# Second attention of a two-layer block: softmax computed token-major and transposed, in place of a second, transposed set of scores

## The chip, the cores and the metric

The kernel runs as one program on the 8 NeuronCores of one Trainium2 chip. Each core computes one batch element (128 tokens of 128 features) and no core waits for another. The metric is the device time of one execution in microseconds (us), that of the slowest core. A core has five engines with queues of their own, which meet only through semaphores: PE (matrix products), DVE (vector), ACT (scalar functions), POOL (general purpose), SP (which here issues most DMAs).

## The reference, cut to what matters

```python
x = x + L0_xattn(ctx, ctx, layernorm(x), ...)      # 16 heads, no mask
x = x + L0_ffn(layernorm(x), ...)                  # shared and routed experts
# second attention: one head, 120 context keys, masked
Q = layernorm(x) @ Wq + bq;  K = ctx @ Wk + bk;  V = ctx @ Wv + bv
scores = where(mask, Q @ K.T / sqrt(128), -1e9)    # 128 tokens x 120 keys
x = x + softmax(scores) @ V @ Wo + bo
x = x + L1_ffn(layernorm(x), ...)                  # three tree-routed networks q, k, v, then attention of 128x128
```

All inputs are float32. The change lies in the third line pair, the second attention, and in what feeds the layernorm behind it.

## The kernel before, in words

There are no loops over tiles: the whole core's share is one 128x128 tile, and the program is five hand-written instruction lists, one for each engine. The order on each engine is the order of the text, and a `wait_ge` names what an instruction waits for. Two layouts occur: token-major (a token in each partition) and transposed (a feature or a key in each partition). A product of two 128x128 float32 tiles is two passes on PE (`x2` in a row). `warm` products multiply zeros, to keep PE occupied.

Around the second attention the program does this. DVE writes the stream `x2` (L485) and its statistics; POOL takes the power -1/2 (`rstd_of`, L237), which gives `rstd[:, 2]`. PE transposes `x2` (L719) and ACT copies that to `x2T`. PE makes token-major scores `S1` (L723, 128 tokens by 120 keys) and the centred, transposed stream `XC2` (L724). DVE scales the scores by rstd and adds the mask into `s1` (L496). These token-major scores serve one end only: their row maximum `s1max` (L499). The exponential is taken of a second, transposed set of scores: PE spreads rstd over all partitions (`spread(RB2, 2)`), DVE multiplies it into `x2nT` (`normalize(2, RB2)`, L404), PE multiplies the keys with that (L731) and subtracts the maximum by a product with `minusid`, minus the identity (L734); ACT then takes the exponential with the bias `ccol` per key (L373), which gives the transposed probabilities `p1T` with no further step. `ccol` needs a product (L715), a second, transposed load of the mask (`maskT`) and three ACT instructions (L334, L335, L362).

Row sums come from two products: `ones` by `p1T` gives the sums spread over all partitions (`SUMB`, L739), and a 130th column of ones in `vom`, the values, gives them token-major in column 129 of `MIX1` (L741). The output is kept unnormalised: the new stream is sum * x2 + p @ values, transposed in `xcT[3]` (L502, L505) and token-major in `xc[3]` (L509), and the layernorm behind it takes care of the sum, with `sumsq0` = EPS * sum * sum (L508) in its variance (L512). POOL then gives `rstd[:, 3]`, PE spreads it (`spread(RB3, 3)`, L571), DVE makes `x3nT`.

Behind that PE multiplies with the last network's weights: node scores (L752), two groups of "up" products of the raw `xcT[3]` (L747, group `UPS[0]`, then the spread of `rstd[:, 3]`, then `UPS[1]`), four groups of `x3nT`, then the "down" products (L775) and the last attention (L801 to L809). The last attention is made in the way that the change brings to the second one: DVE maximum of token-major scores (L553), ACT exponential with accumulated sums (L392), PE transpose (L805), ACT copy (L394), PE product (L809).

Of the kernel before, what the change touches and what calls it, by code (L numbers as in the profile page):

```python
# [54 lines left out]
P_C, P_V, P_M = 0, 128, 256  # L55
# [3 lines left out]
def build(nc: bass.Bass, x, packx, packk, packb, packc, half, mask, maskT, up0, down0, w1, w2, leafb, out):  # L59
    stack = ExitStack()  # L60
    with stack:
# [3 lines left out]
        def sem(name):  # L65
            return stack.enter_context(nc.semaphore(name))
# [32 lines left out]
        xnT = [None, sb("x1nT", [D, T]), sb("x2nT", [D, T]), sb("x3nT", [D, T])]  # L99
# [18 lines left out]
        voT, vom = sb("voT", [D, S2]), sb("vom", [S2, DM + 1])  # L118
        aqc, x2, x2T = sb("aqc", [128, D]), sb("x2", [T, D]), sb("x2T", [D, T])
        stats2, mv2 = sb("stats2", [T, 6]), sb("mv2", [T, 2])  # L120
        minusid, ones = sb("minusid", [T, T], BF16), sb("ones", [128, T])
        maskT_sb, mscaleT, mnegT, ccol = sb("maskT_sb", [S2, 1], U8), sb("mscaleT", [S2, 1]), sb("mnegT", [S2, 1]), sb("ccol", [S2, 1])
        s1, s1max, p1T = sb("s1", [T, S2]), sb("s1max", [T, 1], BF16), sb("p1T", [S2, T])
# [47 lines left out]
        s_aqp, s_mid1 = sem("centred_wq_psum"), sem("ones_ready")  # L171
        s_cp, s_cpr, s_mk, s_vomp, s_vom = (
            sem("ctx_product"), sem("ctx_product_read"), sem("mask_step"), sem("values_psum"), sem("values_centred"))
        s_as, s_am, s_ax, s_asT, s_ae, s_asb, s_av, s_avT = (
            sem("attn1_scores"), sem("attn1_masked"), sem("attn1_max"), sem("attn1_scoresT"), sem("attn1_exp"), sem("attn1_sum_spread"),
            sem("attn1_out"), sem("attn1_outT"))
        s_maskT, s_mT, s_ccol, s_mid, s_st, s_ss0, s_rs3 = (
            sem("maskT_loaded"), sem("maskT_step"), sem("bias_column"), sem("minus_identity"), sem("stream_scaled"),
            sem("eps_scaled"), sem("sum_reciprocal"))
# [16 lines left out]
        XT2, S1, RB2, S1T, XC2 = bank[0], bank[2], bank[3], bank[4], bank[1]  # L196
# [16 lines left out]
        def _(sp):  # L213
# [10 lines left out]
            sp.dma_start(maskT_sb[:, :], maskT).then_inc(s_maskT, 16)  # L224
# [8 lines left out]
        def _(pool):  # L233
# [26 lines left out]
            def slots(pad):  # L260
# [12 lines left out]

            pool.wait_ge(s_zeros, 3)
            pool.affine_select(minusid[:, :], minusid[:, :], [[-1, T]], ALU.not_equal, -1.0, base=0, channel_multiplier=1
                               ).then_inc(s_mid, 1)
# [39 lines left out]
        def _(act):  # L316
# [82 lines left out]
        def _(dve):  # L399
            def normalize(i, RB):  # L400

                dve.wait_ge(s_xcT, i)
                dve.wait_ge(s_rb, i)
                dve.tensor_tensor(xnT[i][:, :], (x2T if i == 2 else xcT[i])[:, :], RB[:, 0:T], ALU.mult).then_inc(s_xn, 1)  # L404
# [4 lines left out]
            dve.memset(minusid[:, :], 0.0).then_inc(s_zeros, 1)  # L409
            dve.memset(ones[:, :], 1.0).then_inc(s_mid1, 1)  # L410
            dve.memset(vom[:, DM:DM + 1], 1.0).then_inc(s_mid1, 1)
# [96 lines left out]
            dve.tensor_scalar(sumsq0[:, :], MIX1[:, DM:DM + 1], MIX1[:, DM:DM + 1], EPS, ALU.mult, ALU.mult).then_inc(s_ss0, 1)  # L508
            dve.scalar_tensor_tensor(xc[3][:, :], xc[2][:, :], MIX1[:, DM:DM + 1], MIX1[:, 0:DM], ALU.mult, ALU.add).then_inc(s_xc, 1)  # L509
# [4 lines left out]
            dve.reciprocal(rsum3[:, :], MIX1[:, DM:DM + 1]).then_inc(s_rs3, 1)  # L514
# [47 lines left out]
        def _(pe):  # L562
# [152 lines left out]
            pe.matmul(CTXP[0:S2, P_C:P_C + 1], kT1[:, :], pc[:, C_BQ:C_BQ + 1], start=True, stop=True).then_inc(s_cp, 1)  # L715
# [21 lines left out]
            pe.wait_ge(s_mid1, 2)  # L737
            pe.wait_ge(s_ae, 1)
# [94 lines left out]
def _layout(a):  # L833
# [48 lines left out]
    return cores  # L882


ORDER = ("x", "packx", "packk", "packb", "packc", "half", "mask", "maskT", "up0", "down0", "w1", "w2", "leafb")


# [14 lines left out]
```

## Time and profile before

| what | value |
|---|---|
| time, median of 3 runs | 46.19 us (46.09 to 46.52) |
| the profiled execution's own time | 46.5 us |
| its span on the slowest core (core 1) | 44.8 us; the eight cores 43.0 to 44.8 us |
| busy on core 1 | PE 38.9 us (87%), DVE 23.5, POOL 19.1, ACT 18.5 |
| chain that ended last | PE 77%, DVE 6%, DMA 5%, issue 2%, ACT 2%, POOL 1% |
| stretch from `x2` to the first product of the last network (L485 to L752) | 23.50 to 28.49 us |
| weights w1 and w2 | 1536 KB each, landed 14.2 us after issue at 7.27 and 7.99 us |

The span is the time from the first to the last instruction of one core; the time of an execution is longer by what lies before and after it. The chain is followed back from the last instruction, at each step to what released it. Rows of the trace give start, duration, engine, line and the tiles (out<-in); a bracket tells how long the engine had been idle and what released it. PE's rows come twice: PEld is the load of the stationary operand, PE the product.

### The profile page before, as it was taken

What the parts mean: (1) busy time and instruction counts of PE and PEld (TensorE: products, weight loads), DVE (VectorE), ACT (ScalarE), POOL (GpSimd) and SP (SyncE); (2) the same over time, 40 slices, a digit from 0 to 9 for tenths busy, and PEclk for the clock granted to TensorE, in tenths of its full rate; (3) what the DMA queues carried; (4) which work ended last, traced back from release to release, by engine and by line L of the source; (5) the groups of instructions that cost most, each with busy time, mean ns of one, the idle gap of its engine ahead of it and who ended that gap; (6) DMA issues with size and microseconds to landing.
All of it is one profiled execution on the core that took longest, in us unless ns stands there. A gap on an engine that the chain in (4) does not pass through costs nothing.

```text
span 44.8 us, 983 instructions; the slowest of 8 cores (43.0 to 44.8 us)
## 1 busy us (share of the span) xinstructions
PE 38.9 (87%) x359; PEld 31.7 (71%) x359; DVE 23.5 (52%) x70; ACT 18.5 (41%) x55; POOL 19.1 (43%) x42
## 2 busy tenths in 40 slices
PE   1956999999999999999997987999999999999400
PEld 1206997558696868989992736489799999996200
DVE  1913842039702572596928341917899694941020
ACT  0920222000929925769966222000361999105200
POOL 3782097199899801329200920080018099300000
PEclk9999999999999999999999999999999999999996
DMA  0262899989469999999520000000000000000001
GB/s 0 50 126 26 209 241 242 298 251 310 107 178 377 362 340 322 340 384 340 220 81 0 0 7 0 0 0 0 0 7 0 0 0 0 0 0 0 15 3 55
DMA packets 2012, 5.48 MB, mean 122 GB/s; under 512 B 599, under 2 KB 1367, under 8 KB 1751
## 3 DMA queue, kind: packets, MB, share of 16 engines
q1 hardware_dynamic: 1863, 5.34, 39.5%
q10 hardware_dynamic: 144, 0.07, 0.6%
q8 instruction: 3, 0.05, 0.4%
q14 instruction: 2, 0.02, 0.1%
HBM read 5.35 MB, written 0.07 MB: 121 GB/s over the span
## 4 chain that ended last, share of the span: by engine, by line
PE 77%; DVE 6%; DMA 5%; issue 2%; ACT 2%; POOL 1%; DVEq 0%
PE bank L747 13%; PE bank L775 12%; PE bank L566 6%; DMA px<-in_packx 5%; PE bank L680 5%; PE bank L598 5%; PE bank L576 4%; PE bank L709 4%; PE bank L590 2%; PE bank L583 2%; PE bank L620 2%; PE bank L571 1%; POOL rstd L237 1%; DVE wqrow L413 1%; PE bank L627 1%
## 5 line engine op out<-in xcount | busy, mean ns | idle before, releaser
L566 PE MATMUL bank<-zero 128*128 128x128 f16 (+1 forms) x37 | 6.8, 325 | 1.0 <-DVE zero L406 1.0
L313 POOL TENSOR_TENSOR hid<-biased,taken 128x512 f32<-128x512 f32 x3 | 3.9, 1295 | 4.3 <-ACT biased L383 4.3
L237 POOL TENSOR_TENSOR rstd<-ve,minushalf 128x1 f32<-128x1 f32 x3 | 1.7, 568 | 8.5 <-DVE ve L512 3.3
L566 PEld LDWEIGHTS bank<-zero 128*128 128x128 f16 x37 | 3.9, 131 | 1.7 <-DVE zero L406 1.0
L383 ACT ACTIVATE biased<-bank,pc 128x128 f32<-128x128 f32 x8 | 2.3, 368 | 6.2 <-PE bank L747 6.2
L327 ACT ACTIVATE probT<-bank 120x512 f32<-120x512 f32 x4 | 2.2, 597 | 5.1 <-PE bank L590 5.1
L747 PE MATMUL bank<-x3nT,w_sb 128*128 128x128 f32 x32 | 4.2, 280 | 0.0
L747 PEld LDWEIGHTS bank<-x3nT,w_sb 128*128 128x128 f32 x32 | 3.8, 192 | 0.1
L775 PE MATMUL bank<-hid,w_sb 128*128 128x128 f32 x32 | 3.8, 277 | 0.0
L775 PEld LDWEIGHTS bank<-hid,w_sb 128*128 128x128 f32 x32 | 3.7, 192 | 0.0
L431 DVE TENSOR_REDUCE negmax<-bank 128x4 bf16<-128x480 f32 x4 | 2.4, 650 | 1.9 <-PE bank L576 1.9
L383 ACT ACTIVATE biased<-scaled,pc 128x128 f32<-128x128 f32 x8 | 2.4, 406 | 0.0
L775 PE MATMUL bank<-w_sb,hid 128*128 128x128 f32 x16 | 2.3, 276 | 0.0
L541 DVE SCALAR_TENSOR_TENSOR hid<-biased,taken 128x512 f32<-128x512 f32 x2 | 2.2, 1092 | 0.1
L747 PE MATMUL bank<-x3cT,w_sb 128*128 128x128 f32 x16 | 2.2, 281 | 0.0
L747 PEld LDWEIGHTS bank<-x3cT,w_sb 128*128 128x128 f32 x16 | 2.0, 194 | 0.2 <-issue 0.2
L709 PE MATMUL bank<-down_sb,gated 128*128 128x128 f32 x16 | 2.1, 281 | 0.0
L775 PEld LDWEIGHTS bank<-w_sb,hid 128*128 128x128 f32 x16 | 2.0, 191 | 0.0
L583 PEld LDWEIGHTS bank<-xqn,ctxpad 32*120 32x120 f32 x32 | 1.4, 223 | 0.9 <-issue 0.9
L576 PE MATMUL bank<-ctxpad,xq 32*128 32x480 f32 x8 | 2.0, 1083 | 0.0
L680 PE MATMUL bank<-x1nT,up_sb 128*128 128x128 f32 x14 | 1.9, 282 | 0.0
L709 PEld LDWEIGHTS bank<-down_sb,gated 128*128 128x128 f32 x16 | 1.9, 191 | 0.0
(210 smaller groups left out, 86.7 us busy)
## 6 DMA issues: line engine op xcount, KB each, us to landing
w_sb<-in_w SPq DMA_DIRECT2D x2, 1536.0 KB, 14.2
up_sb<-in_up SPq DMA_DIRECT2D x1, 576.0 KB, 6.3
down_sb<-in_down SPq DMA_DIRECT2D x1, 576.0 KB, 8.3
pc<-in_packc SPq DMA_DIRECT2D x1, 301.5 KB, 4.0
pb<-in_packb SPq DMA_DIRECT2D x1, 193.0 KB, 3.1
leafb_sb<-in_leafb SPq DMA_DIRECT2D x1, 192.0 KB, 4.6
half_sb<-in_half SPq DMA_DIRECT2D x1, 96.0 KB, 8.2
px<-in_packx ACTq DMA_DIRECT2D x1, 72.5 KB, 2.4
```

What stands on the lines that cost most here:

```text
L313: pool.tensor_tensor(hid[:, 4 * g:4 * g + 4, :], biased[:, 4 * g:4 * g + 4, :], taken_of(g), ALU.mult).then_inc(s_hp, 1)
L327: act.activation(probT[:, j, :], SCT[j][0:S2, :], ACT.Exp, scale=SCALE).then_inc(s_p, 1)
L383: last = act.activation(biased[:, k, :], src, ACT.Relu, bias=pc[:, C_B1 + k:C_B1 + k + 1])
L431: dve.tensor_reduce(negmax[:, j, :], SC[j][:, 0:PER * S2].rearrange("t (p k) -> t p k", k=S2), AX.X, ALU.max, negate=True).then_inc(s_nm, 1)
L566: pe.matmul(where[:, 0:cols], zero[:, :].broadcast_to([128, 128]), zero[:, :].broadcast_to([128, cols]), start=True, stop=True, skip_group ...
L576: pe.matmul(SC[j][:, 0:PER * S2], xq[32 * j:32 * j + 32, :], ctxpad[32 * j:32 * j + 32, :, :].rearrange("d p k -> d (p k)"), start=True, s ...
L583: pe.matmul(SCT[j][0:S2, p * T:(p + 1) * T], ctxpad[32 * j:32 * j + 32, p, :], xqn[32 * j:32 * j + 32, :], start=(p == 0), stop=False, til ...
L598: last = pe.matmul(dst[32 * p:32 * p + 32, 0:T], pad[:, at:at + 32], probT[:, j, p * T:(p + 1) * T], start=(j == 0), stop=(j == GROUPS - 1 ...
L680: last = pe.matmul(UP[i][:, (c - c0) * T:(c - c0 + 1) * T], up0_sb[:, c * 128:(c + 1) * 128], src[:, :], start=True, stop=True)
L709: last = pe.matmul(Y1[:, 0:D], gated[:, c, :], down0_sb[:, c, :], start=(i == 0 and c == c0), stop=(c == GATED - 1), skip_group_check=True)
L747: last = pe.matmul(fup(g)[:, i * T:(i + 1) * T], w1_sb[:, c * 128:(c + 1) * 128], src[:, :], start=True, stop=True)
L775: return pe.matmul(FACC[net][:, 0:128], *((w, act) if net < 2 else (act, w)), start=start, stop=stop)
```

## The change

The exponential is taken of the token-major scores: `s1max` is now the negated maximum in float32, ACT's exponential (`p1`, L358 of the changed kernel) takes it as bias and accumulates the row sums `p1sum` as a by-product. PE then transposes `p1` and, as a transpose of a broadcast column, spreads `p1sum` into `SUMB`; ACT copies the transposed probabilities to `p1T`. The transposed scores go, and with them the spread of `rstd[:, 2]`, `normalize(2, RB2)`, the product with `minusid`, `ccol` with its product and its three ACT instructions, the load `maskT` (DMA on SP's queue), the tiles `minusid` and `ones`, and the column of ones in `vom`. `sumsq0`, `xc[3]` and `rsum3` now read `p1sum` from SBUF where they read column 129 of `MIX1` in PSUM, and `sumsq0` comes ahead of `streamT` on DVE. Where one `warm` product stood behind L734, two stand behind the product for `vom`.

```diff
             act.activation(aqc[:, :], CVO_P[:, 256:256 + D], ACT.Copy).then_inc(s_cpr, 1)
-            act.wait_ge(s_maskT, 16)
-            act.activation(mscaleT[:, :], maskT_sb[:, :], ACT.Copy, scale=SCALE).then_inc(s_mT, 1)
-            act.activation(mnegT[:, :], maskT_sb[:, :], ACT.Copy, scale=-NEG, bias=NEG).then_inc(s_mT, 1)
...
-            act.wait_ge(s_mT, 2)
-            act.wait_ge(s_cp, 6)
-            act.activation(ccol[:, :], CTXP[0:S2, P_C:P_C + 1], ACT.Identity, scale=mscaleT[:, :], bias=mnegT[:, :]
-                           ).then_inc(s_ccol, 1)
+            act.wait_ge(s_cp, 5)
...
-            act.activation(vom[:, 0:DM], CTXP[0:S2, P_M:P_M + DM], ACT.Copy).then_inc(s_vom, 1)
-            act.wait_ge(s_asT, 1)
-            act.wait_ge(s_ccol, 1)
-            act.activation(p1T[:, :], S1T[0:S2, 0:T], ACT.Exp, bias=ccol[:, :]).then_inc(s_ae, 1)
+            act.activation(vom[:, :], CTXP[0:S2, P_M:P_M + DM], ACT.Copy).then_inc(s_vom, 1)
+            act.wait_ge(s_ax, 1)
+            act.activation(p1[:, :], s1[:, :], ACT.Exp, bias=s1max[:, :], accum_out=p1sum[:, :]).then_inc(s_ae, 1)
+            act.wait_ge(s_apT, 1)
+            act.activation(p1T[:, :], P1T_P[0:S2, 0:T], ACT.Copy).then_inc(s_p1T, 1)
...
             dve.scalar_tensor_tensor(s1[:, :], S1[:, 0:S2], rstd[:, 2:3], cmask[:, :], ALU.mult, ALU.add).then_inc(s_am, 1)
-            normalize(2, RB2)
             dve.wait_ge(s_am, 1)
-            dve.tensor_reduce(s1max[:, :], s1[:, :], AX.X, ALU.max).then_inc(s_ax, 1)
+            dve.tensor_reduce(s1max[:, :], s1[:, :], AX.X, ALU.max, negate=True).then_inc(s_ax, 1)
+            dve.wait_ge(s_ae, 1)
+            dve.tensor_scalar(sumsq0[:, :], p1sum[:, :], p1sum[:, :], EPS, ALU.mult, ALU.mult).then_inc(s_ss0, 1)
...
-            dve.tensor_scalar(sumsq0[:, :], MIX1[:, DM:DM + 1], MIX1[:, DM:DM + 1], EPS, ALU.mult, ALU.mult).then_inc(s_ss0, 1)
-            dve.scalar_tensor_tensor(xc[3][:, :], xc[2][:, :], MIX1[:, DM:DM + 1], MIX1[:, 0:DM], ALU.mult, ALU.add).then_inc(s_xc, 1)
+            dve.scalar_tensor_tensor(xc[3][:, :], xc[2][:, :], p1sum[:, :], MIX1[:, 0:DM], ALU.mult, ALU.add).then_inc(s_xc, 1)
...
-            pe.matmul(CTXP[0:S2, P_C:P_C + 1], kT1[:, :], pc[:, C_BQ:C_BQ + 1], start=True, stop=True).then_inc(s_cp, 1)
...
-            pe.wait_ge(s_r, 2)
-            spread(RB2, 2).then_inc(s_rb, 1)
-            pe.wait_ge(s_ccol, 1)
             pe.wait_ge(s_cpr, 6)
             pe.matmul(CTXP[0:S2, P_M:P_M + DM], voT[:, :], cen[:, :], start=True, stop=True).then_inc(s_vomp, 1)
-            pe.wait_ge(s_xn, 2)
-            pe.matmul(S1T[0:S2, 0:T], aKm[:, :], xnT[2][:, :], start=True, stop=False)
-            pe.wait_ge(s_ax, 1)
-            pe.wait_ge(s_mid, 1)
-            pe.matmul(S1T[0:S2, 0:T], s1max[:, 0:1].broadcast_to([T, S2]), minusid[:, :], start=False, stop=True).then_inc(s_asT, 1)
-            warm(1, WARM2)
+            warm(2, WARM2)
+            pe.wait_ge(s_ae, 1)
+            pe.transpose(P1T_P[0:S2, 0:T], p1[:, :], ident[:, :]).then_inc(s_apT, 1)
+            pe.transpose(SUMB[:, 0:T], p1sum[:, 0:1].broadcast_to([T, 128]), ident[:, :]).then_inc(s_asb, 1)
             pe.wait_ge(s_vom, 1)
-            pe.wait_ge(s_mid1, 2)
-            pe.wait_ge(s_ae, 1)
-            pe.matmul(SUMB[:, 0:T], ones[0:S2, :], p1T[:, :], start=True, stop=True).then_inc(s_asb, 1)
+            pe.wait_ge(s_p1T, 1)
             pe.matmul(MIXT[:, 0:T], vom[:, 0:D], p1T[:, :], start=True, stop=True).then_inc(s_avT, 1)
-            pe.matmul(MIX1[:, 0:DM + 1], p1T[:, :], vom[:, :], start=True, stop=True).then_inc(s_av, 1)
+            pe.matmul(MIX1[:, 0:DM], p1T[:, :], vom[:, :], start=True, stop=True).then_inc(s_av, 1)
```

How the lists stand around the second attention, PE first, from the transpose of `x2` to the first product of the last network. Before:

```order
L719 MATMUL bank<-ident,x 128x128 [waits stream,x1_and_shared]
L566 MATMUL bank<-zero 128x512
L723 MATMUL bank<-aKm,x2T 128x120 [waits mask_step,streamT]
L724 MATMUL bank<-x2T,cen 128x128
L571 MATMUL bank<-ident,rstd 128x128 [waits rstd]
L729 MATMUL bank<-cen,voT 120x129 [waits ctx_product_read,bias_column]
L731 MATMUL bank<-x2nT,aKm 120x128 [waits xnT]
L734 MATMUL bank<-minusid,s1max 120x128 [waits minus_identity,attn1_max]
L566 MATMUL bank<-zero 128x512
L739 MATMUL bank<-p1T,ones 128x128 [waits attn1_exp,ones_ready,values_centred]
L740 MATMUL bank<-p1T,vom 128x128
L741 MATMUL bank<-vom,p1T 128x130
```

With the change, the same stretch of PE's list:

```order
L702 MATMUL bank<-ident,x 128x128 [waits stream,x1_and_shared]
L550 MATMUL bank<-zero 128x512
L706 MATMUL bank<-aKm,x2T 128x120 [waits mask_step,streamT]
L707 MATMUL bank<-x2T,cen 128x128
L709 MATMUL bank<-cen,voT 120x129 [waits ctx_product_read]
L550 MATMUL bank<-zero 128x512 x2
L712 MATMUL bank<-ident,p 120x128 [waits attn1_exp]
L713 MATMUL bank<-ident,p1sum 128x128
L716 MATMUL bank<-p1T,vom 128x128 [waits attn1_pT,values_centred]
L717 MATMUL bank<-vom,p1T 128x129
```

Between the product for `vom` and the mix, four products that waited for POOL, for DVE twice and for ACT are gone; two transposes that wait for ACT's exponential stand there, and the mix waits for ACT's copy. On DVE, from `s1` to the sum of squares, before:

```order
L496 SCALAR_TENSOR_TENSOR s<-bank,rstd,cmask 128x120 [waits mask_step,rstd,attn1_scores]
L404 TENSOR_TENSOR x2nT<-x2T,bank 128x128 [waits rstd_spread,streamT]
L499 TENSOR_REDUCE s1max<-s 128x1 [waits attn1_masked]
L502 TENSOR_TENSOR streamT<-x2cT,bank 128x128 [waits x2_centredT,attn1_sum_spread]
L505 TENSOR_TENSOR x3cT<-bank,streamT 128x128 [waits attn1_outT,stream_scaled]
L508 TENSOR_SCALAR sumsq<-bank 128x1 [waits x2_centred,attn1_out]
L509 SCALAR_TENSOR_TENSOR x3c<-x2c,bank 128x129
L512 ISA square,ve<-x3c,sumsq 128x128 [waits eps_scaled,stream]
```

And with the change:

```order
L480 SCALAR_TENSOR_TENSOR s<-bank,rstd,cmask 128x120 [waits mask_step,rstd,attn1_scores]
L482 TENSOR_REDUCE s1max<-s 128x1 [waits attn1_masked]
L484 TENSOR_SCALAR sumsq<-p1sum 128x1 [waits attn1_exp]
L487 TENSOR_TENSOR streamT<-x2cT,bank 128x128 [waits x2_centredT,attn1_sum_spread]
L490 TENSOR_TENSOR x3cT<-bank,streamT 128x128 [waits attn1_outT,stream_scaled]
L493 SCALAR_TENSOR_TENSOR x3c<-x2c,p1sum,bank 128x129 [waits x2_centred,attn1_out]
L496 ISA square,ve<-x3c,sumsq 128x128 [waits eps_scaled,stream]
```

The maximum now follows `s1` directly, and the small instruction for `sumsq0` moved from behind the mix to ahead of it.

## Rows read from the trace of the kernel before

**Rows 1.** The page's first line: span and instructions.
```profile
span 44.8 us, 983 instructions; the slowest of 8 cores (43.0 to 44.8 us)
```

**Rows 2.** Chain that ended last, core 1, second attention: start us, us, what.
```profile
25.32 0.34 DVE s L496
25.71 0.30 DVE x2nT L404
26.05 0.48 PE bank L731 x2
26.53 0.26 PE bank L734
...
26.81 0.38 ACT p1T L373
27.19 0.14 issue
27.33 0.46 PE bank L739 x2
...
28.91 1.09 PE bank L747 x8
```

**Rows 3.** Timeline of core 1, 25.2 to 26.5: start us, us, engine, instruction [idle before].
```profile
25.23 0.60 POOL L303 TENSOR_SCALAR x2c<-x,mv 128x128 f32<-128x128 f32 x1
25.81 0.18 POOL L304 TENSOR_TENSOR x2c<-mv,x1s 128x1 f32<-128x1 f32 x1
26.17 0.28 DVE L499 TENSOR_REDUCE s1max<-s 128x1 bf16<-128x120 f32 x1 [0.17 <-issue]
```

**Rows 4.** Timeline of core 1, 39.9 to 41.5, the last attention.
```profile
40.00 0.29 DVE L553 TENSOR_REDUCE smax<-bank 128x1 f32<-128x128 f32 x1 [0.64 <-PE bank L801]
40.33 0.37 ACT L392 ACTIVATE p<-bank,smax 128x128 f32<-128x128 f32 x1 [2.16 <-DVE smax L553]
40.59 0.19 ACT L392 ACTIVATION_READ_ACCUMULATOR p<-bank,smax 128x1 f32 x1
...
40.84 0.33 PE L805 MATMUL bank<-ident,p 128*128 128x128 f32 x1
...
41.20 0.28 ACT L394 ACTIVATE p2T<-bank 128x128 f32<-128x128 f32 x1 [0.42 <-PE bank L805]
```

**Rows 5.** The page's costliest groups: busy us, mean ns of one | idle before.
```profile
L383 ACT ACTIVATE biased<-scaled,pc 128x128 f32<-128x128 f32 x8 | 2.4, 406 | 0.0
```

**Rows 6.** Timeline of core 1, 27.8 to 30.4, behind the mix.
```profile
27.82 0.29 DVE L502 TENSOR_TENSOR streamT<-x2cT,bank 128x128 f32<-128x128 f32 x1 [1.37 <-PE bank L739]
...
28.14 0.29 DVE L505 TENSOR_TENSOR x3cT<-bank,streamT 128x128 f32<-128x128 f32 x1
28.35 0.21 DVE L508 TENSOR_SCALAR sumsq<-bank 128x1 f32<-128x1 f32 x1
28.48 0.34 DVE L509 SCALAR_TENSOR_TENSOR x3c<-x2c,bank 128x129 f32<-128x129 f32 x1
...
28.84 0.97 PEld L747 LDWEIGHTS bank<-x3cT,w_sb 128*128 128x128 f32 x8 [0.19 <-issue]
...
29.30 0.57 POOL L237 TENSOR_TENSOR rstd<-ve,minushalf 128x1 f32<-128x1 f32 x1 [3.31 <-DVE ve L512]
...
29.92 0.32 PE L571 MATMUL bank<-ident,rstd 128*128 128x128 f32 x1
...
30.35 0.29 DVE L404 TENSOR_TENSOR x3nT<-x3cT,bank 128x128 f32<-128x128 f32 x1 [1.05 <-PE bank L571]
```

**Rows 7.** Timeline of core 1, where removed start-up and ACT work stood.
```profile
3.19 0.53 DVE L413 COPY wqrow<-px 128x128 f32<-128x128 f32 x1 [0.94 <-DMA px<-in_packx]
...
17.23 0.28 ACT L338 ACTIVATE square<-bank 128x129 f32<-128x129 f32 x1 [0.21 <-PE bank L666]
```

**Rows 8.** Chain that ended last, core 1: zero products of 128 columns, early and later.
```profile
5.00 0.85 PE bank L566 x8
...
16.52 0.17 PE bank L566 x3
```

More of the change, by code:

```diff
@@ L54, with build @@
 C_END = C_B1 + NETS * CH
-P_C, P_V, P_M = 0, 128, 256
+P_V, P_M = 128, 256
 H_END = NETS * 128
-def build(nc: bass.Bass, x, packx, packk, packb, packc, half, mask, maskT, up0, down0, w1, w2, leafb, out):
+def build(nc: bass.Bass, x, packx, packk, packb, packc, half, mask, up0, down0, w1, w2, leafb, out):
     stack = ExitStack()
@@ L98, in build @@
         xcT = [None] + [sb(f"x{i}cT", [D, T]) for i in (1, 2, 3)]
-        xnT = [None, sb("x1nT", [D, T]), sb("x2nT", [D, T]), sb("x3nT", [D, T])]
+        xnT = [None, sb("x1nT", [D, T]), None, sb("x3nT", [D, T])]
         square, ve = sb("square", [T, DM]), sb("ve", [T, 4])
@@ L117, in build @@
         aKm, cmask0, cmask = sb("aKm", [D, S2]), sb("cmask0", [T, S2]), sb("cmask", [T, S2])
-        voT, vom = sb("voT", [D, S2]), sb("vom", [S2, DM + 1])
+        voT, vom = sb("voT", [D, S2]), sb("vom", [S2, DM])
         aqc, x2, x2T = sb("aqc", [128, D]), sb("x2", [T, D]), sb("x2T", [D, T])
         stats2, mv2 = sb("stats2", [T, 6]), sb("mv2", [T, 2])
-        minusid, ones = sb("minusid", [T, T], BF16), sb("ones", [128, T])
-        maskT_sb, mscaleT, mnegT, ccol = sb("maskT_sb", [S2, 1], U8), sb("mscaleT", [S2, 1]), sb("mnegT", [S2, 1]), sb("ccol", [S2, 1])
-        s1, s1max, p1T = sb("s1", [T, S2]), sb("s1max", [T, 1], BF16), sb("p1T", [S2, T])
+        s1, s1max, p1, p1T = sb("s1", [T, S2]), sb("s1max", [T, 1]), sb("p1", [T, S2]), sb("p1T", [S2, T])
+        p1sum = sb("p1sum", [T, 1])
         streamT, sumsq0, rsum3 = sb("streamT", [D, T]), sb("sumsq0", [T, 1]), sb("rsum3", [T, 1])
@@ L169, in build @@
         s_mraw, s_rb1, s_mscaled = sem("moe_raw_up"), sem("rstd1_taken"), sem("moe_raw_scaled")
-        s_aqp, s_mid1 = sem("centred_wq_psum"), sem("ones_ready")
+        s_aqp = sem("centred_wq_psum")
         s_cp, s_cpr, s_mk, s_vomp, s_vom = (
             sem("ctx_product"), sem("ctx_product_read"), sem("mask_step"), sem("values_psum"), sem("values_centred"))
[L174 to L179, printed above, removed]
+        s_as, s_am, s_ax, s_ae, s_apT, s_p1T, s_asb, s_av, s_avT = (
+            sem("attn1_scores"), sem("attn1_masked"), sem("attn1_max"), sem("attn1_exp"), sem("attn1_pT_psum"), sem("attn1_pT"),
+            sem("attn1_sum_spread"), sem("attn1_out"), sem("attn1_outT"))
+        s_st, s_ss0, s_rs3 = sem("stream_scaled"), sem("eps_scaled"), sem("sum_reciprocal")
         s_node = sem("nodes_scaled")
@@ L223, in _ @@
             sp.dma_start(mask_sb[:, :], mask.broadcast_to([128, S2])).then_inc(s_mask, 16)
-            sp.dma_start(maskT_sb[:, :], maskT).then_inc(s_maskT, 16)
             sp.dma_start(half_sb[:, :], half).then_inc(s_half, 16)
@@ L402, in normalize @@
                 dve.wait_ge(s_xcT, i)
-                dve.wait_ge(s_rb, i)
-                dve.tensor_tensor(xnT[i][:, :], (x2T if i == 2 else xcT[i])[:, :], RB[:, 0:T], ALU.mult).then_inc(s_xn, 1)
+                dve.wait_ge(s_rb, 1 if i == 1 else 2)
+                dve.tensor_tensor(xnT[i][:, :], xcT[i][:, :], RB[:, 0:T], ALU.mult).then_inc(s_xn, 1)
             dve.memset(zero[:, :], 0.0).then_inc(s_zero, 1)
@@ L513, in _ @@
                                      ve[:, 3:4]).then_inc(s_ve, 1)
-            dve.reciprocal(rsum3[:, :], MIX1[:, DM:DM + 1]).then_inc(s_rs3, 1)
+            dve.reciprocal(rsum3[:, :], p1sum[:, :]).then_inc(s_rs3, 1)
             normalize(3, RB3)
@@ L756, in _ @@
             up_products(UPS[1], xcT[3]).then_inc(s_raw, 1)
-            pe.wait_ge(s_xn, 3)
+            pe.wait_ge(s_xn, 2)
             def ffn_up(g):
@@ L878, in _layout @@
         own = {"x": np.ascontiguousarray(f["x"][b]), "packx": np.ascontiguousarray(packx), "packk": np.ascontiguousarray(packk), "packb": packb,
-               "mask": np.ascontiguousarray(f["mask_BxS2_bk0"][b][None]),
-               "maskT": np.ascontiguousarray(f["mask_BxS2_bk0"][b][:, None])}
+               "mask": np.ascontiguousarray(f["mask_BxS2_bk0"][b][None])}
         cores.append({**own, **shared})
     return cores
-ORDER = ("x", "packx", "packk", "packb", "packc", "half", "mask", "maskT", "up0", "down0", "w1", "w2", "leafb")
+ORDER = ("x", "packx", "packk", "packb", "packc", "half", "mask", "up0", "down0", "w1", "w2", "leafb")
 def kernel(**inputs):
```

8 lines of the change are left out of this document (1 added, 7 removed).

## The prediction

> **What bounds the kernel now.** I read the page first: one core's span is 44.8 us and the slowest of eight ends the execution [rows 1]. All sums below are made on that execution, 46.5 us with what lies around the span; it is 0.31 above the median of 46.19, inside the spread of the three runs. Then I read the chain of waits from end to end, and in it the second attention [rows 2]: one instruction after another on changing engines, from the scaled scores (`s`, 25.32 to 25.66) by x2nT, two products, the exponential and a sum product to the last network's products. Nothing there is throughput; the stretch costs what its hand-overs and latencies cost. From 28.91 on the chain is PE alone, almost to the last attention, so what the stretch gives or takes, the end should get in full. The timelines then give what the chain leaves out: DVE's maximum and what POOL does meanwhile [rows 3], the last attention, which already works as the second will [rows 4], and the branch behind the mix that fetches the last rstd [rows 6].
>
> **What costs nothing.** The removed memsets stood ahead of `wqrow`, which had been waiting 0.94 for a DMA [rows 7]: no gain while that load comes last. The two ACT instructions on the transposed mask stood ahead of `square`, which still waited 0.21 for PE [rows 7]: none. `ccol` and its product go from a stretch that the chain passes on DVE and POOL (statistics, power -1/2); x2T waits for PE's transpose as before. POOL's removed select ran early, ahead of work that waits for a load; if that cover went, it would be a gain. The load `maskT` leaves SP's queue, so half, w1 and w2 are issued sooner. The chain waits for none of them; were one late, issuing it sooner helps.
>
> **The removed path.** From the end of `s`, 25.66, to the start of x3cT, 28.14 [rows 6]: 2.48. In it lie x2nT, the product L731, L734 (which waited for `s1max`, ready at 26.45), the exponential, a hand-over of 0.14, the sum product of 0.46, and streamT of 0.29 [rows 2, 3, 6].
>
> **The path that replaces it**, step by step from the end of `s`:
> - Hand-over on DVE 0.03 (streamT ends 28.11, x3cT starts 28.14 [rows 6]) and the maximum 0.28 [rows 3]. The negation and the float32 result I cost at nothing: smax in the last attention has both, 0.29 for 128 elements [rows 4].
> - Exponential and accumulated sums. In the last attention the maximum ends at 40.29 and the read of the accumulator at 40.78 [rows 4]: 0.49. That exponential reads PSUM, the new one SBUF; an ACT instruction of 128 elements from SBUF takes 0.406 [rows 5] against 0.37 [rows 4]. Ends 0.49 and 0.53; I take 0.53, as the source is the nearer likeness.
> - Hand-over to PE 0.06 (40.78 to 40.84), and from the start of the transpose to the start of ACT's copy 0.36 (40.84 to 41.20) [rows 4]. Both warm products should be over by then: the product ahead of them no longer stands behind the spread of rstd, and 512 columns take 0.23 at the rate of the later zero products (384 in 0.17 [rows 8]); were they late, the transpose would wait for what is left of one.
> - The copy 0.28 [rows 4].
> - Hand-over from ACT to PE's mix 0.14, the product 0.46, as for the sum product now [rows 2]. The values wait for no one new: `vom` is copied just ahead of the exponential.
> - x3cT behind the mix. streamT is done before, as the spread sums come from a transpose right behind the other. The hand-over from PE to DVE is 0.03 at streamT (27.79 to 27.82 [rows 2, 6]) and 0.11 at x3nT (30.24 to 30.35 [rows 6]); x3cT has two waits as x3nT has, so 0.09, nearer to that.
>
> Sum: 0.03 + 0.28 + 0.53 + 0.06 + 0.36 + 0.28 + 0.14 + 0.46 + 0.09 = 2.23. x3cT starts 0.25 sooner.
>
> **The branch behind the mix.** The eight loads of the first up-group start at 28.84 and take 0.97 together [rows 6]; at about 0.11 apart, the next load could start at 29.73. It is the spread of the last rstd, and that starts at 29.92, 0.05 behind POOL's power, 29.30 to 29.87 [rows 6]. So PE, which the chain shows busy there, in truth waits up to 0.19 for a branch over x3cT, sumsq0, x3c, sum of squares and POOL. The change takes sumsq0 out of it: x3c started 0.13 behind sumsq0 [rows 6], now it can start where sumsq0 did. The branch gets 0.13 shorter. Of the wait that is a gain between 0 (PE's pipeline covers it) and 0.13; I take 0.10, since the loads, which order the pipeline, stand still. What comes next there is PE itself; x3nT is ready at 30.64, before its load's turn.
>
> **Sum**: 0.25 + 0.10 = 0.35 sooner, 46.15 for the profiled execution; scaled to the median, 46.19 x 46.15 / 46.5 = **45.84 us**, 0.75% less. With the open ends (exponential 0.04, hand-over 0.06, branch 0.10 down and 0.03 up) the gain is 0.23 to 0.44.
>
> **Where a rule and a row disagree.** `s1max` waits for `s` alone and could have followed x2nT with no gap or even overlapped it, as sumsq0 starts 0.08 before x3cT has ended [rows 6]. It started 0.17 after x2nT's end (26.00), an idle that nothing in the profile explains [rows 2, 3]. It also started 0.18 after POOL's two writes of x2c were over (25.99) [rows 3]. On all of that the rows cannot tell whether DVE's reduction had been held by POOL. The Trainium skill ("SBUF — State Buffer", section "Who interferes with whom") says that on trn2 a tensor_reduce never contends with GpSimd for the shared port pair. By that rule POOL is not the cause and the sum stays as it is; without it the sum is that of the first rival. No row here shows a reduction from SBUF without POOL beside it and behind a long instruction.
>
> **Rivals.**
> 1. *The maximum starts when it did, not sooner.* If what held `s1max` to 26.17 is POOL's writing (which starts with rstd, as `s` does), it holds it again: 26.17 instead of 25.69, 0.48 late. Then 0.35 - 0.48 = 0.13 slower: 46.63 there, 46.32 at the median. It decides from a delay of 0.35 on; less than that leaves a gain. For it: the 0.18 behind POOL. Against it: `s` and x2nT ran beside the same POOL instruction without a gap [rows 2, 3]. Chance 17%.
> 2. *The gap belongs to a place in DVE's list.* If DVE stalls at that count of instructions whatever stands there, the five that went from ahead of it (three memsets, one wait, one multiply) move the stall to x3cT or near it. Ahead of x3cT it would start when streamT is issued and be hidden by the wait for the mix, or come behind that wait and cost its 0.17 to 0.25 (26.17 less 25.92, the start with the usual overlap). In the costly form 0.35 - 0.25 = 0.10 of gain is left: 46.09. For it: no row gives another cause. Against it: DVE waits long just there. Chance of the costly form 14%. The Trainium skill ("Runtime: NRT & Kernel Launch", section "Instruction fetch mechanics") has each engine refill its instructions in blocks, the crossing costing one DMA tail-bump, mostly hidden. "Mostly hidden" speaks for the forecast; no row here times such a crossing.
> 3. *PE falls to its lower clock.* The new list leaves PE idle twice for about half a microsecond, before the transposes and before the mix; now the gaps are nearer 0.3 to 0.4. Early in the program eight zero products of 128 columns took 0.85, 0.106 each, which is 128 columns at 1.2 GHz; later three took 0.17, at 2.4 GHz [rows 8]. If the clock fell through the first eight products (1.09 [rows 2]), these alone would cost about 1.1 more, and with the next sixteen about 2.9: 46.9 to 48.7. Against it: PE is busy for most of the stretch in both lists. Chance 4%.
> 4. *Nothing arrives*, because a branch that I took for shorter sets x3cT (streamT, say): 46.2. Chance 3%.
>
> The forecast has the remaining 62%.
>
> **Numbers.** The runs of before spread over 0.43 us, the slowest of eight cores decides, and the cores differ by 1.8 us [rows 1] for reasons that the change does not touch; about 1% (0.46 us) is what a measurement of this kernel can tell from no change. The forecast's own range is 0.23 to 0.44 of gain, 45.75 to 45.96, with 0.2 of such spread on either side 45.55 to 46.15. To hold 8 in 10 the range goes up to the first two rivals, 46.45, and down to 45.5. Faster by over 1% means under 45.73: a quarter of the forecast's cases and little else, 0.19. Slower by over 1% is over 46.65: the clock, and the first rival with bad luck, 0.07. Within 1%: 0.74.
>
> **What would show it.** In the profile of the changed kernel: `s1max` starting 0.03 to 0.05 behind the end of `s` (rival 1: at about 0.5; rival 2: the idle is found before x3cT); 0.5 from the maximum's end to the end of the accumulator's read; 0.36 from the start of the first transpose to the start of the copy; x3cT about 2.2 behind `s`, not 2.48; the last rstd's spread with its load directly behind the eight up-loads, and POOL's power ending before it; the same product times (1.09 for eight) after it. The prediction fails if the maximum comes late, if the exponential with its sums takes over 0.8, or if the removed work had held something up outside this stretch, such as the start-up loads.

## The result and the profile after

The changed kernel takes **47.45 us** (median of 4 executions, 46.70 to 48.16) beside 46.14 for the kernel before (46.04 to 46.52): slower clear of the noise, with a ratio of 1.020 (95% interval 1.013 to 1.027); whether by a full 2% is open. The forecast was 45.84 and its range ended at 46.45. Ratios here and below leave out executions in which one die ran slower than the other at a lower clock, or which took over 1.5% longer than the fastest of their kernel; medians are over all.

The execution that was profiled is the best of the four, 46.7 us. Its first line, on the slowest core:

```profile
span 44.5 us, 960 instructions; the slowest of 8 cores (43.0 to 44.5 us)
```

That core's span is 0.3 us *shorter* than before [rows 1], and the execution 0.2 us longer. What lies outside the longest span is 2.2 us here and was 1.7 before. A reader who looks at the span alone would report a gain.

The chain of waits through the second attention, core 2 (start us, us, what; DVEq is the queue of VectorE waiting on a semaphore):

```profile
25.02 0.35 DVE s L480
25.39 0.29 DVE s1max L482
25.71 0.50 ACT p L358 x2
26.20 0.04 issue
26.25 0.34 PE bank L712
26.61 0.28 ACT p1T L360
26.89 0.14 issue
27.03 0.47 PE bank L716 x2
27.50 0.03 issue
27.53 0.02 DVEq L489
27.55 0.47 issue
28.02 0.30 DVE x3cT L490
28.32 0.04 issue
28.36 0.42 PE bank L728 x2
28.78 1.09 PE bank L723 x8
29.87 0.12 PE bank L555
```

Down to the mix every piece is where the forecast put it: the maximum 0.03 behind `s`, exponential and sums 0.50 (0.53 with the hand-over ahead of them), transpose 0.36 to the copy, copy 0.28, hand-over 0.14, mix 0.47, over at 27.50. Then come DVE's wait for the mix (L489, 0.02) and a piece that the forecast did not have: "issue", 0.47 us, in which DVE waits for nothing that the profile shows, and only then x3cT. From the end of `s` (25.36) to x3cT it is 2.66 us instead of 2.23 as forecast and 2.48 before. Behind it the spread of the last rstd takes 0.12 in the chain where it took 0.25 (30.00 to 30.25 before), as forecast. The timeline of the same stretch shows the two places in question (start us, us, engine, instruction [idle before]):

```profile
24.93 0.61 POOL L295 TENSOR_SCALAR x2c<-x,mv 128x128 f32<-128x128 f32 x1
25.39 0.28 DVE L482 TENSOR_REDUCE s1max<-s 128x1 f32<-128x120 f32 x1
...
28.02 0.29 DVE L490 TENSOR_TENSOR x3cT<-bank,streamT 128x128 f32<-128x128 f32 x1 [1.01 <-PE bank L716]
```

The maximum ran beside POOL's writing of x2c and lost nothing. x3cT stood idle 1.01 us, named as waiting for the mix, though the mix was over at 27.50.

### The profile page after: what moved, and what is told of

Read it like the earlier page. It is cut to its first block, busy times and chain, and to the rows that moved or that the text cites. A ratio compares the mean times of both kernels' runs of the same rounds, so it can differ in the third digit from the quotient of the medians.

```text
span 44.5 us, 960 instructions; the slowest of 8 cores (43.0 to 44.5 us)
## 1 busy us (share of the span) xinstructions
PE 38.2 (86%) x354; PEld 31.1 (70%) x354; DVE 22.7 (51%) x66; ACT 18.5 (42%) x54; POOL 19.0 (43%) x41
## 4 chain that ended last, share of the span: by engine, by line
PE 75%; DVE 6%; DMA 5%; issue 3%; ACT 3%; POOL 1%; DVEq 0%
PE bank L723 13%; PE bank L751 12%; PE bank L550 6%; PE bank L664 5%; DMA px<-in_packx 5%; PE bank L582 5%; PE bank L560 4%; PE bank L693 4%; PE bank L567 2%; PE bank L574 2%; PE bank L604 2%; POOL rstd L233 1%; PE bank L611 1%; ACT p L358 1%; PE bank L650 1%
```

## The experiments

Two theories stood at the start. **Place**: DVE has a gap at a fixed place of its list. Counted with its bare waits, the 60th row that DVE has in the trace is `s1max` in the kernel before and x3cT in the changed one, and both stand late (the expectations below call it the 59th). **Operation**: the gap belongs to x3cT, or to the traffic of its moment. Beside them a **clock** theory: in the three other executions of the changed kernel at least one core has a mean granted clock of 0.95 to 0.963, and the slowest core is one of them.

All runs in one table. "DVE +4" means four small instructions more in DVE's list than the kernel named beside it has, "POOL -2" two rows fewer in POOL's. "Outside" is the median of an execution's time less its longest span; "core" the median of all cores' spans; "fallen" the executions in which a core's mean granted clock was under 0.97. Before, over the 110 executions that ran beside these, has 1.67 to 1.87 outside and 7 of 110 fallen.

| run | edit on | time (before) | ratio, interval | outside | core | fallen |
|---|---|---|---|---|---|---|
| changed kernel | | 47.45 (46.14) | 1.020, 1.013 to 1.027 | 2.17 | 44.25 | 3 of 4 |
| e0_after | the same again | 47.41 (46.51) | 1.022, 1.014 to 1.030 | 2.10 | 44.15 | 4 of 4 |
| e1_pad4 | changed: DVE +4 | 46.41 (46.51) | 1.002, 0.998 to 1.007 | 2.08 | 43.45 | 0 of 12 |
| e2_pad5 | changed: DVE +5 | 46.17 (46.51) | one run | 2.07 | 43.55 | 0 of 1 |
| e3_warm | changed: PE busier | 46.79 (46.51) | 1.001, 0.995 to 1.006 | 2.17 | 43.9 | 0 of 12 |
| e5_before_pad4 | before: DVE +4 | 46.08 (46.43) | 0.989, 0.977 to 1.001 | 1.76 | 43.5 | 0 of 3 |
| e6_pad4_act3 | e1, ACT +3 | 46.33 (46.43) | 0.994, 0.986 to 1.003 | 2.12 | 43.2 | 0 of 8 |
| e7_pad4_pool3 | e1, POOL +3 | 46.12 (46.43) | 0.994, 0.986 to 1.002 | 1.84 | 43.5 | 0 of 8 |
| e8_pad4_maskT | e1, load kept | 46.27 (46.43) | 0.987, 0.981 to 0.994 | 2.15 | 43.5 | 0 of 8 |
| e9_pool3 | changed: POOL +3 | 47.11 (46.37) | 1.012, 1.001 to 1.024 | 1.91 | 43.95 | 2 of 4 |
| e10_pad4_pool3_warm | e1, POOL +3, PE busier | 46.29 (46.37) | 1.003, 0.999 to 1.008 | 1.85 | 43.6 | 0 of 13 |
| e11_before_nodiag | before: POOL -2 | 47.15 (46.37) | two runs | 2.20 | 43.9 | 0 of 2 |
| e12_before_pad4 | e5 again | 46.27 (46.37) | 1.002, 0.998 to 1.006 | 1.79 | 43.7 | 0 of 12 |
| e13_pad4_act3_pool3 | e6, POOL +3 | 46.33 (46.31) | 0.996, 0.991 to 1.002 | 1.84 | 43.3 | 0 of 13 |
| e14_pad4_act3_pool1 | e6, POOL +1 | 46.30 (46.31) | 1.004, 0.999 to 1.010 | 2.00 | 43.4 | 0 of 8 |
| e15_pad4_act3_pool2 | e6, POOL +2 | 45.91 (46.31) | 0.994, 0.987 to 1.001 | 1.75 | 43.4 | 0 of 8 |
| e16_lists_restored | e15 again | 46.20 (46.54) | 0.990, 0.981 to 0.998 | 1.79 | 43.3 | 0 of 6 |

### The gap: place or operation

The edit for the place is a few one-element writes near the start of DVE's list, where DVE waits for a load (4 for e1 and e5, 5 for e2):

```diff
             dve.memset(vpad[:, :], 0.0).then_inc(s_zeros, 1)
+            for i in range(4):
+                dve.memset(spare[:, i:i + 1], 0.0)
```

> The changed kernel again, beside the others. Place theory and its rival alike: x3cT starts 2.65 us behind the end of s, with 0.47 of idle ahead of it. Clock theory (PE's longer idle lets the granted clock fall on some cores in some executions, and the slowest core decides): in most executions one to four cores show a mean clock of 0.95 to 0.965 with spans of 45.2 to 46.0 us, the kernel before shows none; time 46.7 to 48.2 us. Its rival (the extra time lies elsewhere, outside the span or in a chance of the first session): no such cores, or as many in the kernel before.

> The changed kernel with four one-element memsets more on DVE ahead of wqrow, where DVE waits for a DMA anyway. Place theory (DVE stalls about 0.45 us at one count of instructions in its list, the 59th traced, whatever stands there): the stall now stands ahead of sumsq0, which waits for the exponential longer than that; x3cT starts 2.2 us behind the end of s instead of 2.65, spans 0.45 shorter. Rival (the idle belongs to x3cT's own hand-over): it still starts 2.65 behind. Clock theory: PE's idle ahead of the node product shrinks from 0.43 to about 0, so fewer cores fall; median 45.7 to 46.3. Its rival: 0.45 below the changed kernel, still about 47.

> Five memsets instead of four. Place theory: the stall stands ahead of s1max, which starts 0.45 to 0.5 us behind the end of s instead of 0.03, and x3cT starts without idle, 2.65 behind s in all. Rival (the idle is x3cT's own): s1max at 0.03, x3cT as in the changed kernel. In the kernel before s1max started 0.17 behind x2nT; a share of POOL in that would show as a start behind POOL's last write of x2c, 0.33 behind s, and not later.

> The kernel before with four one-element writes more on VectorE, at its start; nothing left out. Place theory (the 0.47 us gap stands at a fixed place of VectorE's list, the 59th traced instruction): the four writes take the gap four rows ahead in the program, to the row before the scores are scaled or so, where VectorE waits for the reciprocal deviation anyway, so s1max follows s within 0.03 us and x3cT starts about 2.25 us behind the end of s instead of 2.48; 0.2 us less: 45.9 us, longest span 44.1 to 44.6, time outside it 1.7 to 1.85 as in the kernel before. Rival (the gap belongs to the instruction or to the traffic of its moment): s1max stands 0.17 us late as before, 46.1 us.

With four writes the gap is gone from x3cT. Timeline of DVE, e1_pad4, core 1:

```profile
25.05 0.34 DVE L483 SCALAR_TENSOR_TENSOR s<-bank,rstd,cmask 128x120 f32<-128x120 f32 x1 [0.73 <-POOL rstd L234]
25.43 0.28 DVE L485 TENSOR_REDUCE s1max<-s 128x1 f32<-128x120 f32 x1
26.26 0.21 DVE L487 TENSOR_SCALAR sumsq<-p1sum 128x1 f32<-128x1 f32 x1 [0.56 <-ACT p L359]
...
27.63 0.29 DVE L493 TENSOR_TENSOR x3cT<-bank,streamT 128x128 f32<-128x128 f32 x1 [0.59 <-PE bank L719]
```

x3cT starts 2.24 us behind the end of `s` (25.39), where the sum of the prediction has 2.23. The median of e1, 46.41, ends 0.1 above the 45.7 to 46.3 that were expected, with 2.08 us outside the span. The 60th row is sumsq0 now, which waits for the exponential anyway. With five writes the 60th row is `s1max`, and the expectation of about 0.47 us of delay there fell. Timeline of DVE, e2_pad5, core 1:

```profile
24.95 0.34 DVE L483 SCALAR_TENSOR_TENSOR s<-bank,rstd,cmask 128x120 f32<-128x120 f32 x1 [0.73 <-POOL rstd L234]
25.40 0.28 DVE L485 TENSOR_REDUCE s1max<-s 128x1 f32<-128x120 f32 x1
```

It started 0.11 behind the end of `s` instead of 0.03, and x3cT 2.31 behind it, not 2.65. That miss gives the rule of the price. Here the 60th row starts 0.45 behind the *start* of the row ahead of it (24.95 to 25.40, 0.46 before rounding). In the kernel before it is 0.46 (x2nT 25.71, `s1max` 26.17 [rows 2, 3]). In the changed kernel the row ahead of x3cT is its own bare wait for the mix (L489), 0.02 us long, which the trace starts when the mix is over (27.53 to 28.02: 0.49). All eight cores agree: 0.46 in the kernel before and in e2, 0.48 to 0.50 in the changed kernel and e0. A work row of 0.3 us ahead hides most of the gap; a bare wait hides none, and whatever that row waited for comes first.

So the operation theory falls, and the place theory stands with this price. e5, the kernel before with its 60th row moved to the wait for rstd, goes the same way. Timeline of DVE, e5_before_pad4, core 5:

```profile
25.32 0.29 DVE L405 TENSOR_TENSOR x2nT<-x2T,bank 128x128 f32<-128x128 f32 x1
25.53 0.27 DVE L502 TENSOR_REDUCE s1max<-s 128x1 bf16<-128x120 f32 x1
```

There `s1max` starts 0.21 behind the start of x2nT and no longer 0.46, and x3cT 2.30 behind the end of `s` (27.57 after 25.27) instead of 2.48. What happens at the place is not fully shown. On all eight cores the trace has a fetch of 8,192 bytes of code some 0.65 us behind the late row's start (26.81 on core 1 before, 28.68 on core 2 after), and it moves with the writes. That fits a boundary between two blocks of DVE's code, which the Trainium skill ("Runtime: NRT & Kernel Launch", section "Instruction fetch mechanics") describes with blocks of 16 KiB; on this queue they have half of that. "Mostly hidden", as it says of the crossing, holds in e1 and e2 and does not hold in the changed kernel, where 0.47 us of it were on the path.

### The clock

```diff
-            warm(2, WARM2)
+            warm(4, WARM2)
             pe.wait_ge(s_ae, 1)
...
+            warm(1, WARM2)
             pe.wait_ge(s_vom, 1)
...
-            warm(1)
+            warm(3)
```

> The changed kernel with five more products of zeros: two more ahead of the transposes, one between the transposes and the mix, two more behind the mix, each 512 columns, in stretches in which PE waits. The stall is left as it is. Clock theory: no core falls under 0.98 any more, spans 43.0 to 44.6, time 46.0 to 46.7, spread back to 0.5 us. Rival (the slow cores have another cause): spread and median as for the changed kernel, 46.7 to 48.2. Place theory: x3cT still 2.65 behind the end of s.

First the fall itself. Chain of waits, e0_after, core 5, the slowest core of that execution (45.0 us) at a mean clock of 0.961:

```profile
26.43 0.46 issue
26.89 0.30 DVE x3cT L490
27.19 0.04 issue
27.24 0.42 PE bank L728 x2
27.65 1.84 PE bank L723 x8
29.49 0.21 PE bank L555
29.71 2.56 PE bank L723 x16
```

The eight products that took 1.09 take 1.84, the sixteen behind them 2.56 instead of 1.79 (core 2 of the changed kernel, at full clock, from 29.99). Busy time by stretches of the same core (stretch, its length; busy us and instructions of PE, PEld, DVE, ACT, POOL; then PEclk, the granted clock, DMA share, GB/s):

```profile
26.00:28.00 2.00, 1.58 (x9) 1.00 (x10) 0.98 (x5) 0.00 (x0) 0.09 (x1) 0.95 0.01 4
28.00:30.00 2.00, 2.00 (x11) 2.00 (x11) 0.19 (x1) 0.00 (x0) 0.92 (x2) 0.50 0.00 0
30.00:32.00 2.00, 2.00 (x15) 2.00 (x14) 1.46 (x5) 0.00 (x0) 0.00 (x0) 0.70 0.00 0
```

The grant goes from full (2.4 GHz) to half (1.2 GHz) at about 27.8 (0.95 over the first 2 us is 0.2 us at half), when PE had been busy again since 27.24, and comes back within the sixteen products. What PE did before it, from the start of `s` to the first product of x3cT, in the same view for the kernel before, the changed one, e1 and e3, in that order:

```profile
25.32:28.49 3.17, 2.58 (x16) 1.51 (x15) 1.54 (x7) 0.93 (x3) 0.67 (x2) 1.00 0.01 3
25.02:28.36 3.34, 2.05 (x12) 0.94 (x10) 1.46 (x6) 1.26 (x5) 0.67 (x2) 1.00 0.00 0
25.05:27.98 2.93, 2.05 (x13) 0.94 (x11) 1.47 (x6) 1.27 (x5) 0.67 (x2) 1.00 0.01 3
25.28:28.63 3.35, 3.14 (x17) 1.41 (x16) 1.47 (x6) 1.26 (x5) 0.68 (x2) 1.00 0.00 0
```

PE stood idle 0.59 us of this stretch before, 1.29 in the changed kernel, 0.88 without the gap, 0.21 with more zero products; in e0 it is 1.28 to 1.30 on all eight cores, of which one fell. Where both the gap and the old zero products are (the changed kernel, e0, e9) 9 of 12 executions have a fallen core; take away either, and it is none of 112 (97 of the changed kernel, 15 of the kernel before with four writes on DVE). The bound of 0.97 matters: 12 of these 112 have a core between 0.97 and 0.98. The one of them that was profiled, core 4 of e10 at 0.973, has its full clock as long as PE works, and the lower one in what comes behind:

```profile
26.00:28.00 2.00, 1.87 (x11) 0.90 (x10) 1.10 (x5) 0.28 (x1) 0.00 (x0) 1.00 0.01 4
...
40.00:42.00 2.00, 0.89 (x5) 0.53 (x5) 0.36 (x2) 0.51 (x2) 0.00 (x0) 1.00 0.02 4
42.00:45.40 3.40, 0.00 (x0) 0.00 (x0) 0.00 (x0) 0.00 (x0) 0.00 (x0) 0.63 0.10 24
```

For the other eleven no trace shows where the clock was low. In e3 the gap is still there (x3cT 2.67 behind the end of `s`), and the time falls from 47.41 to 46.79, just over the 46.0 to 46.7 that were expected; one core, at 0.976, is under the 0.98 that was. So the gap's greater cost is the fall that it brings about: e3, without the fall, is 0.6 us faster than e0 with the gap still there, and e1, without both, 1.0. The total of idle time is not the whole rule: the kernel before has less of it than e1, and 7 fallen executions in 110, against none of 72 in the forms that have e1's list on PE and no gap at x3cT.

### The time outside the span

0.33 to 0.43 us remained, in every form of the changed kernel so far. Two candidates were at hand: the missing thirteenth input, and a list other than DVE's. A second block of 8,192 bytes is fetched at 33.4 us before and at 42.5 in the changed kernel, beside the last transfer. The edits, one for each engine whose list became shorter (e6, e7, e8, all on e1):

```diff
+            for i in range(3):
+                act.activation(spareA[:, i:i + 1], zero[0:1, 0:1], ACT.Copy)
...
+            for i in range(3):
+                pool.memset(spareP[0:1, i:i + 1], 0.0)
...
+            sp.dma_start(maskT_sb[:, :], maskT).then_inc(s_maskT, 16)
```

> The changed kernel with the four writes on VectorE and three one-element copies more on ScalarE, which brings ScalarE's list to its length before the change; nothing left out. Disputed is the time outside the longest span: 1.7 to 1.85 us in the kernel before, 2.0 to 2.2 in the changed one and in it with four writes. Code theory: the changed kernel fetches a block of 8,192 bytes of code beside its last transfer, at 42.5 us, where the kernel before has it at 33.4; the block belongs to an engine whose list became shorter. If that is ScalarE, the block is fetched at some other time here and the time outside falls to 1.85 or less: 46.0 us. Input theory (it is the missing thirteenth input, the mask as a column): 2.0 to 2.2 outside, 46.3 us, the block at 42 us as before.

> The changed kernel with the four writes on VectorE and three one-element writes more on GpSimd, which has about its old count again; nothing left out. Code theory with GpSimd as the engine: the block of 8,192 bytes leaves its place beside the last transfer and the time outside the longest span falls to 1.85 us or less: 46.0 us. Code theory with ScalarE or SyncE, or the input theory: the block stays at 42 us and 2.0 to 2.2 us are outside, 46.3 us.

> The changed kernel with the four writes on VectorE and with the thirteenth input and its transfer kept: the mask is loaded as a column that nothing reads; nothing left out. Input theory, and the code theory with SyncE as the engine (it issues that transfer): the time outside the longest span falls to 1.7 to 1.85 us, 46.0 us; where the block of 8,192 bytes then stands tells the two apart (moved away from the end: SyncE's list; still at 42 us: the input). Code theory with another engine: 2.0 to 2.2 us outside, 46.3 us.

With three copies more on ACT the second block goes back to 31.3 to 32.3 us on all cores: it is ACT's code. The time outside stays at 2.12, so that block is not the cause; a fetch in a telling place was the wrong clue. The thirteenth input and its transfer change nothing either, 2.15. Three one-element writes on POOL bring 1.84, with the block still at 41.5 to 42.1 us. Then the same alone on the changed kernel, and the reverse on the kernel before, which drops POOL's instruction for the diagonal:

```diff
-            pool.wait_ge(s_zeros, 3)
-            pool.affine_select(minusid[:, :], minusid[:, :], [[-1, T]], ALU.not_equal, -1.0, base=0, channel_multiplier=1
-                               ).then_inc(s_mid, 1)
...
-            pe.wait_ge(s_mid, 1)
+            pe.wait_ge(s_zeros, 3)
```

> The changed kernel with three one-element writes more on GpSimd, and nothing on VectorE; nothing left out. GpSimd theory (the time outside the longest span hangs on the length of GpSimd's list, which the change shortened by two rows): 1.8 to 1.9 us outside instead of 2.0 to 2.2, while VectorE's gap of 0.47 us stays ahead of x3cT and cores at a lower clock stay as frequent as in the changed kernel, so the time is 0.25 to 0.35 us under the changed kernel's: 46.9 to 47.1 us. Rival (the fall to 1.82 to 1.89 came only together with the four writes on VectorE, or by chance): 2.0 to 2.2 outside, 47.3 us.

> The kernel before without GpSimd's writing of the minus-one diagonal, so that no maximum is taken off the exponents in the second attention; the products that read the diagonal stay. GpSimd's list is two rows shorter, as in the changed kernel; the other engines keep theirs. GpSimd theory: the time outside the longest span rises from 1.7 to 1.85 to 2.0 to 2.2 us and the time by as much: 46.4 to 46.7 us. Rival (the length of GpSimd's list is no cause): 1.7 to 1.85 outside, 46.1 to 46.4 us.

Both went the way of the GpSimd theory: 1.91 with the writes, 2.15 and 2.25 in the two executions without the diagonal, against 1.87 at most in 110 of the kernel before. (The times of e11 tell less: 46.55 is as expected, 47.75 is not, as its slowest core took 45.6 us.) In the trace POOL's list has 58 rows before and 56 after the change (the select and a register move that comes with it). One write more and two more tell how the time goes with the count:

> As e13_pad4_act3_pool3, with one write more on GpSimd instead of three. If the time outside the span goes by steps (as where a block of code ends), it is 2.05 to 2.2 us or 1.8 to 1.9; if it goes in proportion to the rows, 1.95 to 2.05.

> As e13_pad4_act3_pool3, with two writes more on GpSimd, the count before the change. By steps: 1.8 to 1.9 us outside, as with three. If what counts is not the length of the list but the time of GpSimd's rows: 2.05 to 2.2.

Outside the span are 2.1 us with 56 rows, 2.00 with 57, 1.75 and 1.79 with 58 (e15, e16) and 1.84 to 1.91 with 59 (e7, e9, e10, e13). Neither two levels nor a straight line; the length of the list before happens to be the best of the four. What runs there lies outside the first and the last instruction of the trace, and no view shows it, so the mechanism stays open; that POOL's list sets it is shown both ways.

### What is left of the gain

> The changed kernel with four writes more on VectorE, three more on GpSimd, and TensorE kept busier through the second attention: four warm products of 512 columns before the transposes, one between them and the mix, two behind the mix; nothing left out. If the three terms (gap, time outside the span, clock) are separate they add: x3cT 2.25 us behind the end of s, 1.8 to 1.9 outside, no core under a mean clock of 0.98, 45.8 to 46.0 us, a ratio of 0.985 to 0.992 to the kernel before. Rival (the warm products stand in the way of the real ones, as in the changed kernel with them alone): no better than with the writes alone, 46.1 to 46.4 us.

> The kernel before with the four writes on VectorE once more, with more rounds, beside the best form of the changed kernel: what the change is worth once the gap and the time outside the span are out of the comparison. With them out, by my sums, the changed program should be ahead by 0.07 us on the way to x3cT and 0.13 behind it: this kernel 45.95 to 46.15, and 0.1 to 0.2 us slower than the changed one with seven writes and warm products. Rival (the change is worth nothing, or costs): both within 0.05 us, or this one ahead.

> The changed kernel with four writes more on VectorE, three copies more on ScalarE and three writes more on GpSimd; nothing left out. If the gap, the clock and the time outside the span are all of the loss, what is left is the shorter path, 0.2 us, and the gap that the kernel before had, 0.17: longest span 44.0 to 44.3, 1.8 to 1.9 outside, 45.85 to 46.15 us, a ratio of 0.988 to 0.996. Rival (something else in the change costs): 46.3 us or more, a ratio of 1.0 or over.

> The changed kernel with four writes more on VectorE, three copies on ScalarE and two writes on GpSimd, once more, in more rounds. If the predicted steps are worth what the traces say (the way from s to x3cT 2.24 us instead of 2.48, the branch behind the mix 0.13 shorter) and nothing else is lost, 45.8 to 46.0 us and a ratio of 0.988 to 0.996 with its whole interval under 1. Rival (the gain is lost elsewhere): a ratio of 0.997 or over.

Zero products on top of the two lists help no more (e10: its expected 45.8 to 46.0 missed, 46.29), since without the gap no core had fallen that far. e12 is within 0.2% of the kernel before and of e10: of the 0.1 to 0.2 us expected between the two kernels nothing showed in that comparison, and e12 itself, 46.27, is above its 45.95 to 46.15. e13 missed too: 46.33 where 45.85 to 46.15 was expected, beside 46.31. With all three lists at their old lengths (DVE +4, ACT +3, POOL +2) the changed kernel is ahead in e15, 45.91 beside 46.31, and in e16, 46.20 beside 46.54 (expected 45.8 to 46.0), there with the interval below 1: ratio 0.990 (0.981 to 0.998). That interval rests on three of e16's executions, and e8, which has 2.15 us outside and ACT's list short, has 0.987 on as few, so neither is proof by itself. The three runs with all lists at their old length or one row over, e13, e15 and e16, weighted by their intervals, give 0.994 (an estimate, 0.990 to 0.998): a gain of about the size of the 0.75% that was forecast, once the three costs are taken out. The chain of e15 on core 1 has the pieces that were forecast:

```profile
25.26 0.35 DVE s L489
...
27.14 0.14 issue
27.27 0.46 PE bank L725 x2
...
28.60 1.09 PE bank L732 x8
29.69 0.11 PE bank L564
```

From the end of `s` (25.61) to the first eight products of x3cT 2.99 us, where the kernel before has 3.25 (28.91 less 25.66 [rows 2]): 0.26. What ACT's three copies add is not settled: the span of the median core is 43.2 to 43.4 in the runs that have them and 43.45 to 43.6 in the changed ones without them and without the gap.

## Why the prediction was wrong, step by step

- **The path that replaces the old one: right up to the mix.** Every term but the last was met within 0.04 us. The last, 0.09 from the mix to x3cT, measured 0.52 (27.50 to 28.02), by the gap of rival 2. The whole, 2.23, is 2.24 in e1 and e15, where the gap stands elsewhere. That the maximum follows `s` at once settles rival 1: POOL's writing did not hold it, as the Trainium skill's rule has it ("SBUF — State Buffer", "Who interferes with whom"), and the trace agrees, 0.03 us.
- **The branch behind the mix: right.** The spread of rstd 0.12 instead of 0.25; taken 0.10, measured 0.13.
- **Rival 2, the step that failed first.** The gap was rightly described as one that may belong to a place, and its move to x3cT was named. It got 14%, against it "DVE waits long just there", and a price of 0.17 to 0.25. Both came from reading the idle time before `s1max` as the size of the gap. It was its visible remainder: of 0.46 from start to start x2nT covered the rest [rows 2, 3]. Behind a bare wait all of it is exposed, and a long wait ahead hides nothing, as the gap begins when that wait ends. It cost 0.47, nearly twice the costly end. So the memsets that "What costs nothing" put at no gain were not free: they are three of the five rows by which the gap moved.
- **Rival 3, the clock: the mechanism was described, the chance wrong.** The working had PE idle twice; it was idle three times, the third being the gap. The rival was set up as independent of rival 2, but rival 2 brings it: 9 of 12 executions against the 4% given. The price was right in kind and too high in its parts: 0.75 for the eight products instead of 1.1, 1.52 with the sixteen instead of 2.9. That the range it gave, 46.9 to 48.7, holds the median is luck in part: it has neither the gap's own delay nor the time outside the span in it, and the price that was too high makes up for them.
- **"What costs nothing": the step that failed second.** Of POOL's removed select it said that it ran under cover and that a lost cover "would be a gain". It cost 0.35 us, in time that no row shows. The sum took the 1.7 us outside the span as a constant. The thirteenth load and its transfer did cost nothing there, by e8; whether ACT's shorter list cost anything is not settled.
- **A slip in the range.** The upper end of the gain, 0.44, leaves out the 0.04 of the exponential that is listed beside it; with it the end is 0.48. Nothing hangs on it.
- **The sum of what happened**, from e0 beside its own kernel before: 46.51 to 47.41, 0.90. Outside the span 0.36 (1.74 to 2.10). The longest span 0.55 (44.75 to 45.30), which goes with the fall, as e3, with the gap and without the fall, has 44.6. The predicted 0.35 was there and was taken up by the gap (0.43 of delay at x3cT).

## What to carry to other kernels

An idle time that nothing explains is the part of a stall that its neighbours did not hide; price it from the start of the row ahead, count the rows that the edit takes out ahead of it, and look which row will stand there next and whether a bare wait stands before it. Where an edit shortens an engine's list, compare the time outside the span as well as the span; a few one-element writes under an early wait tell on the chip whether it is the place. And a short stall on a small engine can cost more through TensorE's clock than by itself, so look at the granted clock of all cores over several executions, not at the one profile.

## What the runs showed of the hardware

- The working row at a fixed count of DVE's list starts no sooner than 0.46 to 0.50 us behind the start of the row ahead, be it `s1max` (before, e2) or x3cT (changed, e0), and nothing is lost where that row waits for longer (e1) or is itself a long wait (e5).
- The count of rows of POOL, which is off the path and long done (its last products start at 35.50 and take 2.73 us together, of a span of 44.5), sets how long the execution lasts outside the span: 2.1, 2.00, 1.75 and 1.84 us for 56 to 59 rows (e1, e14, e15, e13).
- The lower clock struck one or a few cores out of eight that run the same list with the same idle times (1.28 to 1.30 us of PE on each core of e0); which one changed from execution to execution.
